# A graph network's three Chebyshev layers: rounds unrolled, the next layer's input prepared inside the last round, input packed on two halves of rows, output stored per block

## The chip, the cores and the metric

The kernel runs on one core of one Trainium2 chip. The metric is the device time of one execution in microseconds. Of the core's engines, TensorE (PE, with its weight loads shown apart as PEld), VectorE (DVE), ScalarE (ACT), GpSimd (POOL) and the queue engine SyncE (SP) all take part.

## What is computed

The graph has 3125 nodes with 64 channels. A first stage (a layer norm, a mean over the neighbours, two linear layers with batch norm) gives x. The stage that is changed is the second one: three Chebyshev layers of order 6 with the same graph, cut here to what matters.

```python
def _cheb_conv(x, W, b, row, col, norm, num_nodes):
    Tx0 = x
    out = Tx0 @ W[0]
    Tx1 = _propagate(Tx0, row, col, norm, num_nodes)   # norm-weighted sum over the edges
    out = out + Tx1 @ W[1]
    for k in range(2, W.shape[0]):
        Tx2 = 2.0 * _propagate(Tx1, row, col, norm, num_nodes) - Tx0
        out = out + Tx2 @ W[k]
        Tx0, Tx1 = (Tx1, Tx2)
    return out + b
...
h = jnp.maximum(_layernorm(x, axis=-1), 0.0)           # input of the first layer
pos = h
h = jax.nn.relu(_cheb_conv(pos, W1, b1, row, col, norm, num_nodes))
h = jax.nn.relu(_cheb_conv(h, W2, b2, row, col, norm, num_nodes))
h = jax.nn.relu(_cheb_conv(h, W3, b3, row, col, norm, num_nodes))
out = x + (h + pos)
```

## The kernel before

Earlier phases sort the edges and build a dense matrix of edge counts, `C`, in on-chip memory: 25 tiles of 125 nodes, float16. `perceptron_phase` then computes x and the first layer's input `hN`. The 25 tiles are handled in seven chunks: six of four tiles and one of a single tile (`s.chunks`, `CHUNK = 4`, `NCH = 7`).

`chebyshev_phase` (L1203) runs each layer backwards, by a Clenshaw recurrence of R = 6 rounds, r = 0 to 5. Round 0 has no propagation: it multiplies the layer's input by two of the six weight matrices. Each round from 1 to 5 propagates one vector over the graph: `main(n)` (L1279) is 25 matmuls of 500 columns (125 for the last chunk) that add up one chunk in a PSUM bank, the moving operand being `C` and the stationary one `vs`, the vector scaled and split in two float16 halves by DVE (L1469 to L1474). ACT copies one half of the sum out (L1376), DVE adds the other (`add_parts`, L1404), and TensorE turns the sum back in `combine(n)` (L1319, fp32 against an identity; 64 rows instead of 128 for the last chunk, which has one tile). DVE then finishes the chunk and splits it for the next round. `combine` of round n-2 stands inside `main(n)`, after its first eight matmuls (`lag`), and the first twenty matmuls of the next round's chunk 0 stand ahead of the end of this one (`ahead=1`).

In the even rounds 0, 2 and 4, `combine` also multiplies the layer's input by two weight matrices at once (L1307, fp32). Its stationary operand is `hTc`, the input turned so that channels lie on rows, with a row of ones below for the bias: 65 rows of 125 columns for each tile; the moving operand is `Vt`, 65 rows of 128 columns. An fp32 matmul shows in the trace as two weight loads and two passes.

Between layers, everything waits in turn. In `turn_input` (L1266) TensorE turns the new input (L944) chunk by chunk as DVE ends the last round, ACT copies it to `hTc` (L955), round 0 then multiplies all chunks (L1307), ACT copies the results to `hN` and `bB` (L1362), and DVE splits each chunk as it comes (L1469 to L1474), after a maximum over the whole input (L1488) has gone through POOL (L1255). Matmuls of round 1 start as the parts come. The rounds and layers are loops on every engine (`Fori`).

At the phase's start, the sum that the output needs is made by DVE (L1195) and stored to DRAM (`res_dram`, L1008); DVE waits for that store before its first split. It is loaded again during the last round, and `output_phase` (L1501 on) adds the last layer's output to it in two pieces (L1523) and stores two halves (L1507), in rows of 64 floats.

Of the kernel before, what the change touches and what calls it, by code (L numbers as in the profile page):

```python
# [30 lines left out]
ds = bass.ds  # L31
# [28 lines left out]
TOP = 28000.0  # L60
EPS = 1e-5
# [42 lines left out]
def place(nc, s, ctx):  # L104
# [13 lines left out]
    def run(at, end, rows):  # L118
# [38 lines left out]
    kept = run(at, c_at, [("Vt", D + 1, 3 * K * D, F32), ("stacked", P, D, F32), ("onesf", D, T, F32)])  # L157
    vecs = run(kept, c_at, [
        ("hc", T, G * D, F32), ("W1t", D, s.H, F32), ("W2t", s.H, D, F32), ("vec", P, 6, F32), ("mv", P, 8, F32),
# [7 lines left out]
        ("vs1", T, G * 2 * D, F16), ("bB", T, G * D, F32), ("hTc", D + 1, N, F32),  # L167
# [3 lines left out]
    run(vs1_at, c_at, [("res", T, G * D, F32)])  # L171

    def dram(name, shape):
# [5 lines left out]
        agg_dram=dram("agg_dram", [T, G * D]), res_dram=dram("res_dram", [T, G * D]), **tensors)  # L179
# [790 lines left out]
def perceptron_phase(nc, s, b, A, sem):  # L970
# [5 lines left out]
    hcat_made, rows_set, stacked_made = sem("hcat_made"), sem("rows_set"), sem("stacked_made")  # L976
# [7 lines left out]
    abs_made, omega_summed, res_made, res_stored = sem("abs_made"), sem("omega_summed"), sem("res_made"), sem("res_stored")  # L984
# [15 lines left out]
    with nc.Block() as block:  # L1000
        @block.sync
        def _(sp):
# [4 lines left out]
            sp.wait_ge(res_made, 1)  # L1007
            sp.dma_start(b.res_dram, b.hc[:, :]).then_inc(res_stored, 16)  # L1008

        @block.gpsimd  # L1010
        def _(pool):
            nc.gpsimd.memset(b.onesf[:, :], 1.0).then_inc(ones_set, 1)
            nc.gpsimd.memset(b.Vt[D:D + 1, :], 0.0).then_inc(rows_set, 1)
            pool.wait_ge(rows_set, 1)
# [82 lines left out]
        def _(act):  # L1097
# [22 lines left out]
            act.wait_ge(filters_in, 16 * 3 * (K + 1))  # L1120
# [25 lines left out]
        def _(dve):  # L1146
# [32 lines left out]
            dve.sem_inc(omega_made, 1)  # L1179

# [14 lines left out]
            link(nc.vector.tensor_tensor(b.hc[:, :], b.hc[:, :], b.hN[:, :], ALU.add))  # L1195
            dve.sem_inc(res_made, 1)
# [3 lines left out]
    return res_stored  # L1200


def chebyshev_phase(nc, s, b, A, sem, res_stored):  # L1203
# [5 lines left out]
    ps = b.ps  # L1209
    ones_set = sem("ones_set")  # L1210
    h_turned, h_copied, x_made = sem("x_turned"), sem("x_copied"), sem("layer_input")
    main_made, main_copied, summed = sem("main_made"), sem("main_copied"), sem("summed")
    combined, comb_used = sem("combined"), sem("comb_used")
    parts_made, max_made, max_all = sem("parts_made"), sem("max_made"), sem("max_all")
    dve_own, waited, res_in = sem("dve_own_d"), sem("waited_d"), sem("res_in")
# [3 lines left out]
    R = K  # L1219

    MB, MBANKS, PB, LB, CBK = 0, 4, 4, 6, 2

    def rounds(engine, layer, one):

        one(layer, 0, 0, 0)
        with engine.Fori(0, (R - 2) // 2) as t:
            one(layer, 1 + 2 * t, 1, t)
            one(layer, 2 + 2 * t, 0, t)
        one(layer, R - 1, 1, (R - 2) // 2)

    def is_first(r):
        return isinstance(r, int) and r == 0

    def is_last(r):
        return isinstance(r, int) and r == R - 1

    with nc.Block() as block:
# [9 lines left out]
        def _(pool):  # L1247
# [9 lines left out]
            with pool.Fori(0, 3) as layer:  # L1257
                rounds(pool, layer, one)
# [310 lines left out]
```

## Time and profile before

| | us |
|---|---|
| median of 3 runs | 1017.05 (1016.85 to 1017.13) |
| the profiled execution, its own time | 1015.17 |
| its span, first to last instruction | 1013.5 |
| TensorE busy (matmuls / weight loads) | 876.5 / 572.2 |
| VectorE busy | 681.9 |
| ScalarE busy | 310.6 |
| mean granted TensorE clock, share of full speed | 0.949 |

The Chebyshev phase runs from about 395 to 1001 us of the span. Times in the timeline are starts, in us from the first instruction, followed by the length of the merged piece. A matmul's end is modelled: spacings of starts are more reliable than lengths. "x25" counts instructions; a bracket at the end of a line tells how long the engine sat idle before it and what released it. The granted clock 1.00 is 2.4 GHz, 0.50 is 1.2 GHz.

### The profile page before, as it was taken

The numbers are of one execution on the slowest core, as the hardware profiler recorded it, in microseconds if no ns is written. First come the engines' busy times: TensorE is split into PE (matmuls) and PEld (weight loads), VectorE is DVE, ScalarE is ACT, GpSimd is POOL, SyncE is SP. The second block draws the span as 40 slices with busy tenths as digits, with TensorE's granted clock in tenths as the row PEclk, the third lists the DMA queues.
The fourth block names the chain that finished last, engine by engine and source line by source line (L and its number), as shares of the span: only waits on it lengthen the run. The fifth ranks groups of instructions, "written<-read, shape, count | busy, mean of one in ns | idle before, by whom it ended". The sixth has DMA issues, their size and how long they took to land. (4 is left out here: it accounts for less than half of the span.)

```text
span 1013.5 us, 25970 instructions
## 1 busy us (share of the span) xinstructions
PE 876.5 (86%) x9002; PEld 572.2 (56%) x9002; DVE 681.9 (67%) x1560; ACT 310.6 (31%) x722; POOL 92.3 (9%) x182
## 2 busy tenths in 40 slices
PE   2248888888886974999999989999999999999994
PEld 1147777777776544455555565555555645655642
DVE  4869999999990256766766556667665566666653
ACT  0536767767662362111111131111111411111110
POOL 3511222212205001000000000000000000000000
PEclk9999999999996565999999999999999999999997
DMA  6344544545422010000000000000000000000001
GB/s 211 94 144 144 175 138 157 162 137 174 140 97 82 9 27 33 1 1 1 1 0 0 1 1 0 0 0 0 0 0 0 1 0 0 0 0 0 0 32 32
DMA packets 37821, 50.55 MB, mean 50 GB/s; under 512 B 19327, under 2 KB 24000, under 8 KB 37777
## 3 DMA queue, kind: packets, MB, share of 16 engines
q1 hardware_dynamic: 24927, 44.13, 13.4%
q10 hardware_dynamic: 8338, 4.39, 1.5%
q0 software_dynamic: 4512, 1.51, 1.3%
q8 instruction: 19, 0.31, 0.1%
q14 instruction: 25, 0.20, 0.1%
HBM read 42.62 MB, written 7.39 MB: 49 GB/s over the span
## 5 line engine op out<-in xcount | busy, mean ns | idle before, releaser
L1291 PE MATMUL ps<-C,vs 125*128 125x500 f16 (+1 forms) x2625 | 514.7, 352 | 3.0 <-DVE vs L1474 2.9
L1291 PEld LDWEIGHTS ps<-C,vs 125*128 125x128 f16 x2625 | 241.3, 98 | 245.9 <-DVE vs L1474 6.3
L1376 ACT ACTIVATE other<-ps 64x250 f32<-64x250 f32 (+1 forms) x195 | 71.5, 367 | 475.8 <-PE ps L1291 466.7
L628 DVE TENSOR_TENSOR hot<-digits,iotas 128x2560 f16<-128x2560 f16 x125 | 184.9, 1482 | 14.8 <-PE ps L695 9.0
L1404 DVE TENSOR_TENSOR sum<-ps,other 64x250 f32<-64x250 f32 (+1 forms) x195 | 79.0, 405 | 152.9 <-ACT other L1376 150.0
L695 PE MATMUL ps<-hot 128*128 128x125 f16 x1250 | 95.7, 222 | 32.1 <-DVE hot L628 31.0
L742 ACT ACTIVATE C<-ps 125x625 f32 (+1 forms) x125 | 89.8, 719 | 71.4 <-PE ps L695 68.1
L695 PEld LDWEIGHTS ps<-hot 128*128 128x128 f16 x1250 | 76.6, 99 | 44.2 <-ACT C L742 23.0
L505 ACT ACTIVATE C<-ps 125x500 f32 (+3 forms) x175 | 88.4, 539 | 13.3 <-PE ps L484 13.3
L478 PE MATMUL ps<-hs,C 125*128 125x129 f16 x625 | 70.4, 222 | 16.0 <-ACT stageh L512 15.7
L571 POOL DMA_DIRECT2D dk<-in_dst_dram x100 | 54.7, 549 | 172.3 <-issue 172.3
L1307 PE MATMUL ps<-Vt,hTc 65*125 x450 | 60.9, 282 | 1.3 <-ACT bB L1362 1.3
L1307 PEld LDWEIGHTS ps<-Vt,hTc 65*125 65x125 f32 x450 | 57.9, 194 | 6.8 <-ACT bB L1362 1.5
L484 PE MATMUL ps<-ident,C 125*128 125x125 f16 x625 | 60.6, 219 | 0.4 <-ACT C L505 0.3
L478 PEld LDWEIGHTS ps<-hs,C 125*128 (+1 forms) x625 | 46.6, 97 | 22.4 <-issue 19.0
L1255 POOL PARTITION_ALL_REDUCE mx<-mx x18 | 6.4, 353 | 565.9 <-DVE mx L1482 493.9
L1319 PE MATMUL ps<-identf,sum 128*125 128x128 f32 (+1 forms) x210 | 42.3, 282 | 4.3 <-DVE sum L1404 4.3
L650 DVE TENSOR_TENSOR oe<-rel,iotas 128x704 f32<-128x704 f32 x50 | 44.2, 883 | 0.0
L1474 DVE TENSOR_TENSOR vs<-ua,vs 125x256 f16<-125x256 f32 (+1 forms) x105 | 41.7, 397 | 3.6
L1319 PEld LDWEIGHTS ps<-identf,sum 128*125 128x125 f32 (+1 forms) x210 | 33.9, 187 | 14.5 <-DVE sum L1404 6.4
L484 PEld LDWEIGHTS ps<-ident,C 125*128 (+1 forms) x625 | 40.2, 98 | 2.1 <-ACT C L505 0.8
L708 PE MATMUL ps<-fx,oe 128*32 128x64 f32 x2200 | 39.7, 224 | 0.0
(177 smaller groups left out, 671.2 us busy)
## 6 DMA issues: line engine op xcount, KB each, us to landing
fx<-in_edge_attr_dram SPq DMA_DIRECT2D x50, 352.0 KB, 3.7
fx<-in_edge_attr_dram SPq DMA_DIRECT2D x25, 384.0 KB, 3.9
fx<-in_edge_attr_dram SPq DMA_DIRECT2D x25, 320.0 KB, 3.7
key_dram<-keyf SPq DMA_DIRECT2D x4, 512.0 KB, 8.1
key_dram<-keyf ACTq DMA_DIRECT2D x4, 512.0 KB, 7.4
dk<-in_dst_dram POOLq DMA_DIRECT2D x50, 5.5 KB, 3.3
xa<-in_x_dram SPq DMA_DIRECT2D x1, 781.2 KB
h_dram<-xca SPq DMA_DIRECT2D x1, 781.2 KB
```

What stands on the lines that cost most here:

```text
L478: nc.tensor.matmul(b.ps[0:P, SUMS * BANK:SUMS * BANK + s.HW], b.C[:, ds(i * s.NP + k * T, P)], b.hs[:, k * s.HW:(k + 1) * s.HW], start=(k ...
L484: last = nc.tensor.matmul(b.ps[0:P, at:at + T], b.C[:, ds(i * s.NP + k * T, P)], b.ident16[0:T, 0:T], start=True, stop=True)
L505: nc.scalar.activation(b.C[:, ds(i * s.NP + k0 * T, kn * T)], b.ps[0:T, at:at + kn * T], ACT.Copy).then_inc(q.c_stored, 1)
L571: sp.dma_start(dk[:, FAT[j]:FAT[j] + n], A.dst[ds(first, P * n)].rearrange("(p c) -> p c", p=P)).then_inc(landed, 16)
L628: return nc.vector.tensor_tensor(nc_to, digit.unsqueeze(3).broadcast_to([P, blocks, 2, P, HALF]), both_iotas.unsqueeze(1).broadcast_to([P, ...
L695: last = nc.tensor.matmul(b.ps[0:P, at:at + M], o_l[:, :, h], o_m[:, :, h], start=(h == 0), stop=(h == HALF - 1))
L742: nc.scalar.activation(to, counts, ACT.Copy).then_inc(q.bt_made, 1)
L1291: last = nc.tensor.matmul(ps[:, at:at + kn * T], source[:, k * 2 * D:(k + 1) * 2 * D], b.C[:, k * s.NP + k0 * T:k * s.NP + (k0 + kn) * T], ...
L1307: last = nc.tensor.matmul(ps[0:T, lins + k * 2 * D:lins + (k + 1) * 2 * D], b.hTc[:, (k0 + k) * T:(k0 + k + 1) * T], b.Vt[:, ds(weights, 2 ...
L1319: last = nc.tensor.matmul(to, total[n % 2][0:rows, k * T:(k + 1) * T], b.identf[0:rows, 0:rows], start=True, stop=True, is_transpose=(rows ...
L1376: last = nc.scalar.activation(other[n % 2][to_row:to_row + D, 0:w], ps[row:row + D, at + k * T:at + k * T + w], ACT.Copy)
L1404: last = nc.vector.tensor_tensor(total[n % 2][row:row + D, 0:w], ps[row:row + D, at + k * T:at + k * T + w], other[n % 2][row:row + D, 0:w ...
```

## The change

Rounds and layers are written out instead of looped. The turned input is packed: `hTp` holds even tiles on rows 0 to 63 and odd tiles on rows 64 to 127, `Vt` is loaded on both halves of rows, and the two products of a pair of tiles go to two PSUM banks. Each of the two bank pairs (4, 5 and 6, 7) now holds a chunk's products, its turned sum and its turned input, and `pair_free` makes TensorE wait until all earlier contents have been read. The bias is no longer a 65th row: it is loaded to all partitions and DVE adds it in round 4. In the last round of layers 0 and 1, `turn_input` and `linear` of the next layer stand between pieces of `main`, ACT copies and DVE splits chunk by chunk there, and round 1 of the next layer starts chunk 0 and chunk 1 in pieces between them. The scale of the next layer's first split comes from a bound made at the start of the last round instead of from the input's own maximum; for layer 0 it is a constant (`LN_TOP`). At the phase's start, the turning, multiplying and copying of a chunk alternate. The residual sum stays on chip (`hc`), the last layer adds it while it clips, and SP stores each chunk as it is made; `output_phase` is gone.

```diff
-    kept = run(at, c_at, [("Vt", D + 1, 3 * K * D, F32), ("stacked", P, D, F32), ("onesf", D, T, F32)])
+    kept = run(at, c_at, [("Vt", P, 3 * K * D, F32), ("onesf", D, T, F32), ("cb", T, 3 * D, F32),
+                          ("cmax", T, 3, F32), ("hc", T, G * D, F32)])
...
-        ("vs1", T, G * 2 * D, F16), ("bB", T, G * D, F32), ("hTc", D + 1, N, F32),
+        ("vs1", T, G * 2 * D, F16), ("bB", T, G * D, F32), ("hTp", P, (G + 1) // 2 * T, F32),
...
-            sp.wait_ge(res_made, 1)
-            sp.dma_start(b.res_dram, b.hc[:, :]).then_inc(res_stored, 16)
...
+            for half in range(2):
+                for layer, (w, c) in enumerate(V):
+                    to = b.Vt[half * D:(half + 1) * D, layer * K * D:(layer + 1) * K * D]
+                    pool.dma_start(tiles3(to, D), w.rearrange("k i o -> i k o")).then_inc(filters_in, 16)
             for layer, (w, c) in enumerate(V):
-                at = layer * K * D
-
-                for r in range(K):
-                    pool.dma_start(b.Vt[0:D, at + r * D:at + (r + 1) * D], w[K - 1 - r, :, :]).then_inc(filters_in, 16)
-                pool.dma_start(b.Vt[D:D + 1, at + (K - 1) * D:at + K * D], c.unsqueeze(0)).then_inc(filters_in, 16)
-            nc.gpsimd.memset(b.stacked[:, :], 0.0).then_inc(stacked_made, 1)
-            for half in range(2):
-                pool.wait_ge(stacked_made, half + 1)
-                nc.gpsimd.affine_select(out=b.stacked[:, :], in_=b.stacked[:, :], compare_op=ALU.not_equal, fill=1.0,
-                                        base=-half * D, pattern=[[-1, D]], channel_multiplier=1
-                                        ).then_inc(stacked_made, 1)
+                pool.dma_start(b.cb[:, layer * D:(layer + 1) * D],
+                               c.unsqueeze(0).broadcast_to([T, D])).then_inc(biases_in, 16)
...
-            link(nc.vector.tensor_tensor(b.hc[:, :], b.hc[:, :], b.hN[:, :], ALU.add))
-            dve.sem_inc(res_made, 1)
...
+    MB, MBANKS, PAIRS = 0, 4, 4
+    HALFB = CHUNK // 2 * 2 * D
...
+    def lins_at(n):
+
+        return (PAIRS + 2 * (n % 2)) * BANK
+
+    def props_at(n):
+
+        return lins_at(n) + HALFB
+
+    def turned_at(n):
+
+        return lins_at(n) + BANK + HALFB
...
+            out = A.out.rearrange("(i p) c -> p i c", p=T)
+            for n, (k0, kn) in enumerate(s.chunks):
+                sp.wait_ge(out_made, n + 1)
+                sp.dma_start(out[:, k0:k0 + kn, :],
+                             tiles3(b.hc[:, k0 * D:(k0 + kn) * D], D)).then_inc(out_stored, 16)
+            sp.wait_ge(out_stored, 16 * NCH)
...
+            def pair_free(n):
+
+                for used, count in ((prop_used, props[n % 2]), (lin_used, lins[n % 2]), (h_copied, turns[n % 2])):
+                    if count:
+                        pe.wait_ge(used, count)
+
+            def turn_input(layer, n):
+                k0, kn = s.chunks[n]
+                if layer:
+                    pe.wait_ge(x_made, (layer - 1) * NCH + n + 1)
+                pair_free(n)
+                turn_rows(nc, s, b, b.hN, turned_at(n), k0, kn).then_inc(h_turned, 1)
+                turns[n % 2] = layer * NCH + n + 1
+
+            def linear(layer, r, n):
+
+                k0, kn = s.chunks[n]
+                pe.wait_ge(h_copied, layer * NCH + n + 1)
+                pair_free(n)
+                weights = layer * K * D + (K - 2 - r) * D
+                for k in range(kn):
+                    rows, tile = slice(k % 2 * D, (k % 2 + 1) * D), (k0 + k) // 2
+                    at = lins_at(n) + k % 2 * BANK + k // 2 * 2 * D
+                    last = nc.tensor.matmul(ps[0:T, at:at + 2 * D], b.hTp[rows, tile * T:(tile + 1) * T],
+                                            b.Vt[rows, weights:weights + 2 * D], start=True, stop=True)
+                last.then_inc(lin_made, 1)
+                lins[n % 2] = nth_lin(layer, r) * NCH + n + 1
...
+            def combine(layer, r, n):
+                if r % 2 == 0:
+                    linear(layer, r, n)
+                turn_sums(layer, r, n)
...
+                turn_input(0, n)
+                if n:
+                    linear(0, 0, n - 1)
+            linear(0, 0, NCH - 1)
+            for k in range(0, ready, CHUNK):
+                main(0, 1, 0, range(k, k + CHUNK))
+                main(0, 1, 1, range(k, k + CHUNK))
...
+                    for n in range(2, NCH):
+                        main(layer, r, n, range(lag))
+                        combine(layer, r, n - 2)
+                        if last_round and onward and n > 2:
+                            linear(layer + 1, 0, n - 3)
+                        if last_round and onward and n < NCH - 1:
+                            main(layer, r, n, range(lag, late))
+                            turn_input(layer + 1, n - 2)
+                            main(layer, r, n, range(late, G))
+                        else:
+                            main(layer, r, n, range(lag, G))
+                    if not last_round:
+                        combine(layer, r, NCH - 2)
+                        main(layer, r + 1, 0, range(sooner))
+                        combine(layer, r, NCH - 1)
+                        main(layer, r + 1, 0, range(sooner, ready))
+                    elif onward:
+                        after = layer + 1
+                        main(after, 1, 0, range(lag))
+                        turn_sums(layer, r, NCH - 2)
+                        turn_input(after, NCH - 3)
+                        main(after, 1, 0, range(lag, sooner))
+                        linear(after, 0, NCH - 3)
+                        turn_input(after, NCH - 2)
+                        turn_sums(layer, r, NCH - 1)
+                        main(after, 1, 1, range(lag))
+                        linear(after, 0, NCH - 2)
+                        turn_input(after, NCH - 1)
+                        main(after, 1, 1, range(lag, sooner))
+                        linear(after, 0, NCH - 1)
+                        main(after, 1, 0, range(sooner, ready))
+                        main(after, 1, 1, range(sooner, ready))
...
+            def copy_input(layer, n):
+                k0, kn = s.chunks[n]
+                act.wait_ge(h_turned, layer * NCH + n + 1)
+                rows, w, at = min(kn, 2) * D, (kn + 1) // 2 * T, turned_at(n)
+                nc.scalar.activation(b.hTp[0:rows, k0 // 2 * T:k0 // 2 * T + w], ps[0:rows, at:at + w],
+                                     ACT.Copy).then_inc(h_copied, 1)
+
+            def copy_linear(layer, n):
+
+                k0, kn = s.chunks[n]
+                act.wait_ge(lin_made, nth_lin(layer, 0) * NCH + n + 1)
+                if layer:
+                    act.wait_ge(x_seen, (layer - 1) * NCH + n + 1)
+                elif n == 0:
+                    act.wait_ge(res_made, 1)
+                for later, to in enumerate(bs):
+                    last = nc.scalar.activation(by_lin(to[:, k0 * D:(k0 + kn) * D], kn), lin_of(n, kn, later), ACT.Copy)
+                    last.then_inc((b_copied, lin_used)[later], 1)
...
+                copy_input(0, n)
+                if n:
+                    copy_linear(0, n - 1)
+            copy_linear(0, NCH - 1)
...
+                        if 2 <= n < NCH - 1:
+                            copy_linear(after, n - 2)
+                        if 1 <= n < NCH - 2:
+                            copy_input(after, n - 1)
+                    for n in range(NCH - 3, NCH):
+                        copy_input(after, n)
+                        copy_linear(after, n)
...
+                    if r == R - 2:
+                        c = b.cb[:, layer * D:(layer + 1) * D].unsqueeze(1).broadcast_to([T, kn, D])
+                        dve.wait_ge(lin_used, done)
+                        link(nc.vector.tensor_tensor(tiles3(later, D), tiles3(later, D), c, ALU.add))
...
+                if layer == L - 1:
+                    res = chunk(b.hc, n)
+                    nc.vector.scalar_tensor_tensor(res, ua, 0.0, res, ALU.max, ALU.add).then_inc(out_made, 1)
+                    return
+                nc.vector.tensor_scalar(chunk(b.hN, n), ua, 0.0, None, ALU.max).then_inc(x_made, 1)
+                dve.wait_ge(x_made, layer * NCH + n + 1)
+                nc.vector.tensor_reduce(b.mxp[:, NCH + n:NCH + n + 1], chunk(b.hN, n), AX.X,
+                                        ALU.max).then_inc(x_seen, 1)
...
+            nc.vector.tensor_tensor(b.hc[:, :], b.hc[:, :], b.hN[:, :], ALU.add).then_inc(res_made, 1)
+            link(nc.vector.memset(b.mx[:, 1:2], LN_TOP))
+            link(nc.vector.tensor_scalar(bound, spread(0, 0), LN_TOP, None, ALU.mult))
+            scales()
+            for n in range(NCH):
+                split_linear(0, n)
...
+                    if onward or not last_round:
+                        next_bound(layer, r)
...
+                    for n in range(NCH):
+                        if 0 < n < NCH - 1:
+                            add_parts(layer, r, n + 1)
+                        finish(layer, r, n)
+                        if last_round and onward and n:
+                            split_linear(layer + 1, n - 1)
+                    if last_round and onward:
+                        split_linear(layer + 1, NCH - 1)
```

## Rows read from the trace of the kernel before

**Rows 1.** The page: busy time of each engine in us, share of the span, instructions.

```profile
PE 876.5 (86%) x9002; PEld 572.2 (56%) x9002; DVE 681.9 (67%) x1560; ACT 310.6 (31%) x722; POOL 92.3 (9%) x182
```

**Rows 2.** Timeline of TensorE (start, length, line, operands), rounds 3 and 4 of layer 0.

```profile
520.22 3.54 PE L1291 MATMUL ps<-C,vs 125*128 125x500 f16 x16
523.69 0.43 PE L1319 MATMUL ps<-identf,sum 64*125 64x64 f32 x2
524.05 9.03 PE L1291 MATMUL ps<-C,vs 125*128 125x500 f16 x42
532.71 1.06 PEld L1307 LDWEIGHTS ps<-Vt,hTc 65*125 65x125 f32 x8
532.91 1.04 PE L1307 MATMUL ps<-Vt,hTc 65*125 x8
533.79 0.38 PE L1319 MATMUL ps<-identf,sum 128*125 128x128 f32 x2
```

**Rows 3.** Groups by line and shape, whole span: count | busy us, mean ns of one | idle before.

```profile
L1307 PEld LDWEIGHTS ps<-Vt,hTc 65*125 65x125 f32 x450 | 57.9, 194 | 6.8 <-ACT bB L1362 1.5 <-issue 0.5
```

**Rows 4.** Timeline of TensorE from layer 1's last round into layer 2.

```profile
791.81 4.19 PE L1291 MATMUL ps<-C,vs 125*128 125x500 f16 x25
...
804.18 5.79 PE L1307 MATMUL ps<-Vt,hTc 65*125 x48
...
815.54 9.03 PE L1291 MATMUL ps<-C,vs 125*128 125x500 f16 x42 [0.34 <-DVE vs L1474]
```

**Rows 5.** Timeline, the same two marks at the first boundary, layer 0 into 1.

```profile
589.99 4.19 PE L1291 MATMUL ps<-C,vs 125*128 125x500 f16 x25
...
614.98 9.02 PE L1291 MATMUL ps<-C,vs 125*128 125x500 f16 x42
```

**Rows 6.** Timeline of DVE behind the second boundary: split of one chunk to the next.

```profile
807.50 0.42 DVE L1469 TENSOR_REDUCE mxp<-hN 125x1 f32<-125x256 f32 x1
...
809.10 0.41 DVE L1469 TENSOR_REDUCE mxp<-hN 125x1 f32<-125x256 f32 x1
```

**Rows 7.** Timeline from the perceptron's end through the first layer's start.

```profile
392.73 1.83 DVE L1195 TENSOR_TENSOR hc<-hc,hN 125x1600 f32<-125x1600 f32 x1
...
396.11 5.65 PE L944 MATMUL ps<-identf,hN 125*128 125x125 f32 x26 [13.70 <-PEq L1346]
...
401.70 5.79 PE L1307 MATMUL ps<-Vt,hTc 65*125 x48
402.87 0.38 ACT L1362 ACTIVATE hN<-ps 125x256 f32<-125x256 f32 x1 [0.25 <-PE ps L1307]
403.15 0.38 ACT L1362 ACTIVATE bB<-ps 125x256 f32<-125x256 f32 x1
...
413.14 9.03 PE L1291 MATMUL ps<-C,vs 125*128 125x500 f16 x42 [0.34 <-DVE vs L1474]
```

**Rows 8.** Timeline of the perceptron: one period of turning, multiplying and copying.

```profile
338.89 1.21 PE L944 MATMUL ps<-identf,hc 125*128 125x125 f32 x4
...
340.03 2.03 PE L1060 MATMUL ps<-hT,W1t 64*128 64x500 f32 x2
340.14 0.76 ACT L955 ACTIVATE hT<-ps 64x250 f32<-64x250 f32 x2 [0.47 <-PE ps L944]
342.00 0.93 PEld L944 LDWEIGHTS ps<-identf,hc 125*128 125x128 f32 x4 [1.46 <-issue]
```

**Rows 9.** Stretches of that time: busy time of each engine, then PEclk, DMA share, GB/s.

```profile
338.00:340.00 2.00, 2.00 (x6) 0.93 (x4) 0.22 (x1) 0.68 (x1) 0.00 (x0) 0.50 0.00 0
```

**Rows 10.** Timeline of the end, and an earlier store of 31.2 KB with what followed it.

```profile
1000.86 0.19 DVE L1457 TENSOR_SCALAR hN<-ua 125x64 f32<-125x64 f32 x1
...
1002.40 0.28 SPq L1507 DMA_DIRECT2D out_dram<-res  x1
...
311.48 0.28 ACTq L551 DMA_DIRECT2D agg_dram<-stagef  x1
313.84 0.34 SPq L1003 DMA_DIRECT2D agg<-agg_dram  x1
```

More of the change, by code:

```diff
@@ L60 @@
 TOP = 28000.0
+LN_TOP = 8.0
 EPS = 1e-5
@@ new lines, in turn_sums @@
+            def turn_sums(layer, r, n):
+                k0, kn = s.chunks[n]
+                q = nth(layer, r)
+                pe.wait_ge(summed, q * NCH + n + 1)
+                if r % 2:
+                    pair_free(n)
+                half = (kn + 1) // 2
+                for k in range(half):
+                    both = k + half < kn
+                    rows = P if both else D
+                    to = tiles3(ps[0:T, props_at(n):props_at(n) + 2 * half * D], half * D)
+                    to = to[:, 0:1 + both, k * D:(k + 1) * D]
+                    last = nc.tensor.matmul(to, total[n % 2][0:rows, k * T:(k + 1) * T],
+                                            b.identf[0:rows, 0:rows], start=True, stop=True, is_transpose=(rows == P))
+                last.then_inc(prop_made, 1)
+                props[n % 2] = q * NCH + n + 1
@@ new lines, in _ @@
+            for layer in range(L):
+                for r in range(1, R):
+                    if r > 1:
+                        main(layer, r, 1, range(ready))
+                    main(layer, r, 0, range(ready, G))
+                    main(layer, r, 1, range(ready, G))
+                    last_round, onward = r == R - 1, layer + 1 < L
+                    for n in range(2, NCH):
[30 more added lines that the diff above has]
+                        main(after, 1, 1, range(sooner, ready))
+                    else:
+                        turn_sums(layer, r, NCH - 2)
+                        turn_sums(layer, r, NCH - 1)
@@ new lines, in copy_main @@
+            def copy_main(layer, r, n):
+                k0, kn = s.chunks[n]
+                q = nth(layer, r)
+                act.wait_ge(main_made, q * NCH + n + 1)
+                if q * NCH + min(n, 1) * (n - 1):
+                    act.wait_ge(summed, q * NCH + min(n, 1) * (n - 1))
+                at, half = (MB + n % MBANKS) * BANK, (kn + 1) // 2
+                pieces = [(0, D, 0)] + [(D, 0, half)] * (kn > 1)
+                for to_row, row, k in pieces:
+                    w = min(half, kn - k) * T
+                    last = nc.scalar.activation(other[n % 2][to_row:to_row + D, 0:w],
+                                                ps[row:row + D, at + k * T:at + k * T + w], ACT.Copy)
+                last.then_inc(main_copied, 1)
@@ L1407, in add_parts, with chunk @@
                 last.then_inc(summed, 1)
-            def one(layer, r, odd, pair):
-                target, first_round, last_round = bs[odd], is_first(r), is_last(r)
-                done = (layer * R + r) * NCH
-                start = 0 if first_round else in_first + pair * (in_odd + in_even) + (0 if odd else in_odd)
-                chain.turn(layer * in_layer + before + start)
-                column = layer * K + r
-                if not first_round:
+            def chunk(tensor, n):
+                k0, kn = s.chunks[n]
+                return tensor[:, k0 * D:(k0 + kn) * D]
```

377 lines of the change are left out of this document (137 added, 240 removed).

## The prediction

> **What bounds the kernel now.** I read the page first: TensorE is busy for 876.5 of the span's 1013.5 us [rows 1]. The chain of waits on the page is of no use here, since it holds only the last two additions. So I read the timeline of TensorE in three kinds of stretch. Inside a layer it never rests: 42 main matmuls take 8.86 us from start to start, 0.211 each [rows 2], and the same pace returns after every `combine`. There only TensorE's own work counts, and DVE's and ACT's costs nothing as long as it keeps up. Between layers TensorE has nothing left to propagate, and turns and multiplies the whole new input alone [rows 4, 5]. At the phase's start and end it waits for others altogether [rows 7, 10]. The change touches all four places, so I sum them apart, in us of the profiled execution: 1015.17 for a span of 1013.5. The median of the runs is 1.88 above that; I add the sum to the median.
>
> **The end.** The last result stands at 1000.86 + 0.19 = 1001.05 [rows 10], the span ends at 1013.5: 12.45 us for two additions and two stores of 3125 rows in all. Afterwards six stores have left before the last chunk, under TensorE's work. What remains behind the last result is the clip that also adds (some 0.3 more on DVE, for three chunks whose clips run in the tail), a store's issue of 0.28, and the landing of a small store: an earlier one of 31.2 KB, just what the last chunk has, was followed by the next phase 2.1 us after its issue ended [rows 10]. The store before it has 500 rows; 3125 took 10.5 us from 1002.68 to about 1013.2, less some 2 of latency 2.7 ns a row, so it adds about 1. Together 3.7 us: **8.7 gained** (7.5 to 9.5).
>
> **The two layer boundaries.** Before: I count from the end of main work on chunk 5. At the second boundary that is 791.81 + 17 x 0.211 = 795.39 (the piece of 25 holds 17 of chunk 5 and the first 8 of chunk 6). Main runs at full pace again at 815.54, with sixteen matmuls of round 1 done (3.37) and chunk 6's 25 short ones (1.38): 20.15 - 4.75 = 15.4 us that are not main work. At the first boundary it is 589.99 + 3.58 to 614.98, less 4.75: 16.7 [rows 4, 5].
>
> After, the same tasks stand between main matmuls. Turning is 26 passes and an fp32 pass costs 0.11 (eight from 532.91 to 533.79) [rows 2]: 2.85. The turned sums of chunks 4 to 6 are 0.22, 0.22 and 0.45. The products are six groups of four tiles and one tile; their price is the next part's, 0.88 a group by my choice, 0.5 for the single one: 5.8. Following the program's order with these prices, TensorE is held once, about 0.5, where `turn_sums` of chunk 6 needs the bank pair that ACT is still copying chunk 4's products from. Sum: 10.0. DVE has two sum halves, four finishing and four splitting operations for a chunk, about 0.42 each with a split 1.6 long [rows 6]: 4.1 us against TensorE's period of 25 x 0.211 and more, so it keeps up, and the last two splits end before the twenty-first matmul of chunk 0 asks for them. The new bound (ten tiny DVE operations and the POOL step) falls where DVE has time. **Gain 5.4 + 6.7 = 12.1** (8.1 with the products at 1.21 a group).
>
> **The products inside rounds 2 and 4.** There are 36 groups of four tiles in the three layers; a single tile joins a turned sum that has 64 rows already, at nothing. Today a group's eight passes cost 0.88 and its loads run ahead under main work [rows 2]. Two things change. First, 64 rows instead of 65. Of this the trace has one case: the turned sum of the last chunk. Sixteen main matmuls from 520.22 end at 523.60, and main goes on at 524.05: 0.45 for two passes that should cost 0.22, and its loads start only with it [rows 2]. So going into 64 rows and out again costs 0.23; a group followed by an fp32 turn has one more load (0.11) that cannot run ahead: 0.33. The Trainium skill, TensorEngine Tiling (Array Packing), section Key Properties, says that a change of tiling mode drains TensorE; the 0.23 agrees with that rule, which speaks against the change.
>
> Second, the halves may run beside each other. The trace shows no pair of matmuls on different halves, so I bound it. If none overlap, a group is 0.88 + 0.33 = 1.21. If the second pass of each tile runs beside the first of the next, eight steps become five: 0.55 + 0.33 = 0.88, no change. I take this end: eight weight loads of 0.194 [rows 3] would need 1.55 one after another and took 1.06 [rows 2], so loads overlap already within one set of rows. It is a lean, not proof. **0** (up to 11.9 lost). The bias on DVE is one operation of 0.42 more in round 4, with the parts of chunk 5 and 6 ready some 2 us before they are asked for; hidden.
>
> **The phase's start.** Before, DVE's last addition ended at 392.73 + 1.83 and TensorE began 1.55 later; round 1 was at full pace at 413.14 with sixteen done, in effect at 413.14 - 3.37 = 409.8 [rows 7]. After, the addition moves beside TensorE: it begins at 394.2, and DVE's wait for the stored sum goes as well. But the order is new: turning chunk n+2 waits in `pair_free` for ACT's copy of chunk n's products, which waits for those, and so on: a ring, where before all turns and then all products ran back to back. Behind the waiting turn stand all further products and every main matmul. The nearest rows are the perceptron's ring of turn, copy, product, copy. There four passes and the change to the product took 1.14 (338.89 to 340.03), the copy began 1.25 after the first load [rows 8], and the granted clock was 0.50, 1.2 GHz, in this two-microsecond stretch and in the six behind it [rows 9]. At this clock a pass costs 5.65 / 26 = 0.217 [rows 7]. A period of the new ring is then the turn 1.14, five steps of products to the copy 1.47, two copies 0.66 (403.15 + 0.38 - 402.87), 0.06 back: 3.33. First copy done at 4.1, four periods, then the last turn and two products, 2.65: 20.1 us, to 414.3. The main matmuls then start at the low clock; before, it lasted 5.6 us from the first pass to the faster ones at 401.70 [rows 7], at half pace, so 2.5 lost. In effect 416.8: **6.9 lost** (10.9 if halves don't overlap; 2.6 gained if the clock is high throughout).
>
> **No effect.** The filters are loaded by six transfers in place of 21; their readers start tens of microseconds into the perceptron, and TensorE works on the degrees meanwhile. Unrolling saves branches that the trace shows nobody waiting for.
>
> **Sum.** -8.7 - 12.1 + 0 + 6.9 = -13.9: 1017.05 - 13.9 = **1003.1**.
>
> **The rivals.** *The halves don't overlap.* Then each group pays its change of mode for nothing: 11.9 in the rounds, boundaries give 8.1, the start costs 10.9: -8.7 - 8.1 + 11.9 + 10.9 = +6.0, **1023.0**, slower. For it: loads and matmuls are the same length, 0.11, so one load path alone would set the pace; against it, the overlapped loads of rows 2 and 3. It decides the sign from 1.11 a group on, since the 0.33 between the ends is worth 19.9 in all. The Trainium skill, TensorEngine Tiling (Array Packing), Key Properties, says that different tiles load and multiply in parallel; by that rule the forecast holds, and no row here shows it.
>
> *The start doesn't go slow.* If TensorE is granted 2.4 GHz in the ring, its period is about 2.1 and the start gains 2.6 instead: **993.6**. For it: full clock came during dense fp32 passes before [rows 7]; against it: the perceptron's ring stayed low [rows 9].
>
> *The waits move in.* If turn, copy, product, copy and split of the last chunks don't hide under the forty main matmuls of the boundary, each boundary keeps about one such chain, 0.6 + 0.4 + 0.9 + 0.7 + 1.6 = 4.2 plus handoffs: 9 lost, **1012**. For it: DVE reads what ACT copies in strict order, so one late copy holds all; against it: in my walk each is ready 1 to 3 us early.
>
> **How the numbers follow.** Chances: forecast 0.52, no overlap 0.28, fast start 0.10, waits 0.10. A difference under 0.2%, about 2 us, can't be told from none here. The first, third and nearly all of the fourth are faster, 0.67; cases between 1015 and 1019 lie mostly between forecast and first rival, 0.07; slower 0.26. Bounds about the forecast are -5 and +9; to leave out no more than 0.2 the range takes in the fast start and the near part of the first rival: 993 to 1022.
>
> **What would show it.** Rounds 2 and 4: the start-to-start time of a product group, 0.9 or 1.2, against 0.88. Start: the granted clock from 394 to 415 and the time of the first steady main matmul, about 417. Boundaries: TensorE without idle over 0.5 us and the clock at 1.00. End: 3.7 us from the last result. I am wrong if a group with its changes of mode costs far less than 0.88, if the ring is shorter than I make it, or if the boundaries still stall.

## The result, and the profile after

The changed kernel takes 993.31 us (median of 4 runs, 992.13 to 994.8) against 1017.09 for the kernel before beside it: a ratio of 0.9765, 95% interval 0.9748 to 0.9782. That is 23.8 us, where 13.9 were forecast: inside the range, but 10 us below the forecast. The profiled execution took 992.13 us, with a span of 990.3.

The profile page, busy time of each engine and the granted clock in 40 slices (to set beside [rows 1]):

```profile
PE 868.0 (88%) x9002; PEld 549.0 (55%) x9002; DVE 686.6 (69%) x1594; ACT 303.8 (31%) x704; POOL 81.7 (8%) x162
PEclk9999999999997565699999999999999999999999
```

TensorE is busy for 8.5 us less, and the span is 23.2 shorter; so most of the gain is idle time of TensorE that went. To see where, I cut both timelines of TensorE at the same events: the input `hN` of the phase is ready, then the first turned sum of rounds 1 and 5 of each layer, then the end. These are differences of start times (us):

| stretch | before | after | gained | forecast |
|---|---|---|---|---|
| up to `hN` ready | 392.69 | 391.70 | 1.0 | 0 |
| `hN` ready to turned sums of round 1 | 29.31 | 32.55 | -3.2 | -6.9 |
| rounds 1 to 5 within a layer, three times | 151.28 | 150.35 | 2.8 | 0 |
| first boundary, round 5 to next round 1 | 50.55 | 43.27 | 7.3 | 6.7 |
| second boundary | 49.29 | 43.26 | 6.0 | 5.4 |
| turned sums of the last round 5 to the end | 37.82 | 28.46 | 9.4 | 8.7 |
| sum | | | 23.2 | 13.9 |

The first line can't be put down to the change: over the kernels below, all of which have it, the first turn wanders between 391.9 and 394.4.

The rounds. Timeline of TensorE, rounds 1 and 2 of layer 0 (to set beside [rows 2]):

```profile
450.58 9.03 PE L1302 MATMUL ps<-C,vs 125*128 125x500 f16 x42
459.54 0.70 PE L1285 MATMUL ps<-Vt,hTp 64*125 64x128 f32 x8
460.17 0.48 PE L1320 MATMUL ps<-identf,sum 128*125 128x128 f32 x2
460.49 5.43 PE L1302 MATMUL ps<-C,vs 125*128 125x500 f16 x25
465.86 0.70 PE L1285 MATMUL ps<-Vt,hTp 64*125 64x128 f32 x8
```

A group of four tiles' products (eight passes) runs from 459.54 to 460.17: 0.63, where it was 0.88 [rows 2]. By a change of mode I mean that TensorE goes from matmuls on 128 rows to matmuls on 64 rows, or back. Idle time stands around the group: 42 main matmuls at 0.211 end at 459.44, so 0.10 passes ahead of the group, and the turned sums behind it take 0.32 instead of 0.22. Together 0.83 a group; e8 and e2 show that a part of the 0.63 belongs to the changes of mode too. From group to group it is 6.32 us; before it was 6.37.

The start. Timeline of TensorE, then stretches of 2 us (length, busy time of PE, PEld, DVE, ACT, POOL with counts, granted clock, DMA):

```profile
392.25 2.04 PE L945 MATMUL ps<-identf,hN 125*128 125x125 f32 x8 [10.81 <-PEq L1001]
394.22 1.22 PE L1285 MATMUL ps<-Vt,hTp 64*125 64x128 f32 x8
396.20 1.22 PE L945 MATMUL ps<-identf,hN 125*128 125x125 f32 x4 [0.76 <-ACT bB L1401]
...
399.32 1.22 PE L945 MATMUL ps<-identf,hN 125*128 125x125 f32 x4 [0.76 <-ACT bB L1401]
...
410.88 13.53 PE L1302 MATMUL ps<-C,vs 125*128 125x500 f16 x58
424.25 0.38 PE L1320 MATMUL ps<-identf,sum 128*125 128x128 f32 x2
```

```profile
394.00:396.00 2.00, 1.44 (x10) 0.92 (x8) 0.81 (x7) 0.89 (x3) 0.00 (x0) 0.50 0.04 12
...
410.00:412.00 2.00, 2.00 (x11) 1.09 (x10) 1.02 (x4) 0.89 (x4) 0.00 (x0) 0.50 0.00 0
412.00:414.00 2.00, 2.00 (x8) 0.82 (x7) 1.77 (x9) 0.00 (x0) 0.29 (x1) 0.70 0.00 0
```

The ring is there: each turn waits 0.76 for ACT's second copy, the period is 399.32 - 396.20 = 3.12, and the granted clock is 0.50 (1.2 GHz) until main matmuls have run. TensorE begins 0.55 behind `hN` instead of 3.42, which gives 2.9 us; from the first turn to the turned sums it needs 32.00 instead of 25.89, which takes 6.1.

A boundary, the first. Timeline of TensorE from layer 0 into layer 1 (to set beside [rows 5]):

```profile
574.60 0.38 PE L1320 MATMUL ps<-identf,sum 128*125 128x128 f32 x2
...
607.06 0.40 PE L1320 MATMUL ps<-identf,sum 64*125 64x64 f32 x2 [0.32 <-ACT bB L1401]
...
612.37 5.66 PE L1302 MATMUL ps<-C,vs 125*128 125x500 f16 x26
617.87 0.38 PE L1320 MATMUL ps<-identf,sum 128*125 128x128 f32 x2
```

One hold of 0.32 is all that is left of the waits; it stands at the same place of the second boundary. The clock differs too. In the changed kernel the granted clock is 1.00 all through both boundaries. In the kernel before it is 0.50 from 605.9 to 612.7 at the first boundary and from 800.4 to 803.9 at the second; one stretch of 1 us of each, the clock being the third number from the end:

```profile
606.00:607.00 1.00, 1.00 (x7) 1.00 (x6) 0.92 (x3) 0.37 (x2) 0.00 (x0) 0.50 0.00 0
801.00:802.00 1.00, 1.00 (x7) 1.00 (x7) 0.00 (x0) 0.96 (x3) 0.00 (x0) 0.50 0.03 8
```

In that kernel the 26 turns of the second boundary took 4.81 us (799.37 to 804.18) and those of the first, at the full clock, 3.55 (597.55 to 601.10).

The end. Timeline of DVE and of SP's queue (to set beside [rows 10]):

```profile
985.37 2.37 SPq L1247 DMA_DIRECT2D out_dram<-hc  x3
...
987.21 0.22 DVE L1548 SCALAR_TENSOR_TENSOR hc<-ua,hc 125x64 f32<-125x64 f32 x1
```

The last result is there at 987.43, the last store is issued by 987.74, and the span ends 2.87 behind the result; before it was 12.45.

### The profile page after: what moved, and what is told of

It is laid out like the page before. It is cut to its first block, busy times and chain, and to the rows that moved or that the text cites. A ratio compares the mean times of both kernels' runs of the same rounds, so it can differ in the third digit from the quotient of the medians.

```text
span 990.3 us, 24783 instructions
## 1 busy us (share of the span) xinstructions
PE 868.0 (88%) x9002; PEld 549.0 (55%) x9002; DVE 686.6 (69%) x1594; ACT 303.8 (31%) x704; POOL 81.7 (8%) x162
## 4 chain that ended last, share of the span: by engine, by line
PE 58%; DVE 1%; ACT 1%; issue 1%
PE ps L1302 49%; PE ps L1285 4%; PE ps L1320 3%; PE ps L945 1%; DVE sum L1485 1%; ACT other L1414 0%; ACT hN L1401 0%; ACT bB L1401 0%; DVE ua L1545 0%; DVE ua L1523 0%; DVE hc L1548 0%
## 5 line engine op out<-in xcount | busy, mean ns | idle before, releaser
L696 PE MATMUL ps<-hot 128*128 128x125 f16 x1250 | 95.7, 222 | 32.3 <-DVE hot L629 31.2
L1523 DVE TENSOR_TENSOR ua<-ps,gv 125x256 f32<-125x256 f32 (+1 forms) x105 | 41.2, 393 | 36.4 <-PE ps L1320 35.9
L1320 PE MATMUL ps<-identf,sum 128*125 128x128 f32 (+1 forms) x210 | 45.0, 295 | 2.3 <-DVE sum L1485 1.1
L1285 PE MATMUL ps<-Vt,hTp 64*125 64x128 f32 x450 | 45.4, 313 | 0.0
L1285 PEld LDWEIGHTS ps<-Vt,hTp 64*125 64x125 f32 x450 | 32.9, 198 | 18.5 <-issue 16.3
```

Of the source, the lines that this page charges most:

```text
L696: last = nc.tensor.matmul(b.ps[0:P, at:at + M], o_l[:, :, h], o_m[:, :, h], start=(h == 0), stop=(h == HALF - 1))
L1285: last = nc.tensor.matmul(ps[0:T, at:at + 2 * D], b.hTp[rows, tile * T:(tile + 1) * T], b.Vt[rows, weights:weights + 2 * D], start=True, s ...
L1320: last = nc.tensor.matmul(to, total[n % 2][0:rows, k * T:(k + 1) * T], b.identf[0:rows, 0:rows], start=True, stop=True, is_transpose=(rows ...
```

## The experiments

Three questions: do the halves of rows really work side by side (e1, e2, e8); what does the start's new order cost, and is it the clock (e3, e6, e7, e9); what of the other gains is due to placement (e4, e5). Theory throughout: products on different halves overlap and so pay for their change of mode, the start loses by its ring, the boundaries gain by hiding work under mains, the end by early stores. e1, e2, e3 and e6 ran on one chip (kernel before 1015.75 us), e4, e5, e7 and e8 on another (1016.67), e9 on the second again (1016.95).

**e1: all even tiles of a group first, then all odd ones.**

```diff
-                for k in range(kn):
+                for k in sorted(range(kn), key=lambda k: k % 2):
```

> The changed kernel with one edit: in a product group the two tiles of the upper half of rows come first, then the two of the lower half, instead of alternating. Theory (halves run beside each other, and that alone makes a group short): neighbours now share a half, so only the seam in the middle can overlap. A group in rounds 2 and 4, 0.635 us from its first pass to the turned sums in the changed kernel, becomes 0.85 to 1.07; over 48 groups under the full clock that is 10 to 21 us, with the six groups of the start at the low clock 13 to 26 in all: 1006 to 1019. Rival (64-row products are quick by themselves, with no overlap): no change, 993.

994.84 us, ratio 0.9795 (0.9778 to 0.9811). Timeline of TensorE, and the weight loads of that group in the first 0.1 us (count, ns, first and last start):

```profile
460.70 0.71 PE L1285 MATMUL ps<-Vt,hTp 64*125 64x128 f32 x8
461.34 0.48 PE L1320 MATMUL ps<-identf,sum 128*125 128x128 f32 x2
```

```profile
L1285 PEld LDWEIGHTS ps<-Vt,hTp x2: 180/180/180, 460.7 to 460.7; 64*125 64x125 f32 x2
```

The group stays at 0.64, the period at 6.33, and two loads still start at once. My expectation missed: between these two orders inside a group there is no difference (of the 1.5 between the profiled spans, 1.0 stands ahead of the phase). Either the two halves run ahead of each other beyond program order, or 64-row products are quick by themselves. e8 tells these apart.

**e8: every product on rows 0 to 63.**

```diff
-                    rows, tile = slice(k % 2 * D, (k % 2 + 1) * D), (k0 + k) // 2
+                    rows, tile = slice(0, D), (k0 + k) // 2
```

> Every product of the next input with the weights reads rows 0 to 63, for the odd tiles too (so the odd tiles' products are those of other data). Theory, the two halves of TensorE's rows work side by side: with one half alone the eight products of a group follow one another. A group that took 0.64 us in the changed kernel then takes 0.9 to 1.2 us, the period of rounds 2 and 4 rises from 6.32 to 6.6 to 6.9 us (72 such groups: +20 to +40 us), the ring at the start goes from a period of 3.1 to about 4 us (+3 us), and the whole stands at 1010 to 1030 us. Rival, a product on 64 rows is quick by itself and the halves need not work side by side: group 0.64 us, period 6.3 us, 993 us.

1020.21 us (1019.2 to 1022.93), ratio 1.004 (1.0027 to 1.0054): the whole gain is gone. (That text counted 72 full groups in the rounds; there are 36.) Timeline of TensorE, the same group:

```profile
466.20 1.14 PE L1285 MATMUL ps<-Vt,hTp 64*125 64x128 f32 x8
467.27 0.48 PE L1320 MATMUL ps<-identf,sum 128*125 128x128 f32 x2
467.59 5.44 PE L1302 MATMUL ps<-C,vs 125*128 125x500 f16 x25
472.95 1.14 PE L1285 MATMUL ps<-Vt,hTp 64*125 64x128 f32 x8
```

On one half the group takes 1.07, with the same 0.32 behind it; the period is 6.75. Its eight passes start one by one: the second 0.21 behind the first, the others 0.11 apart, the turned sum 0.20 behind the last. In the changed kernel they start in four pairs, with the same spacings from pair to pair and 0.01 inside a pair; so the overlap is complete, four steps of 0.11 in place of eight. In e1 they start in the same four pairs (460.70 and 460.71 the first), though its program has four passes of one half ahead: no two passes on one half start together in e8, so the halves do run ahead of program order. By the table's cuts, rounds 1 to 5 of a layer take 155.5 instead of 150.35 (15.5 in three layers), the start 6.1 more, the boundaries 2.6 more each: 26.8 of the 27.3 between the two profiled spans. So the overlap is real and worth all of the change's net gain.

**e2: every product on all 128 rows** (so it adds up both tiles of a pair).

```diff
                     at = lins_at(n) + k % 2 * BANK + k // 2 * 2 * D
+                    rows = slice(0, P) if kn > 1 else rows
```

> The changed kernel with every product of a full chunk taken over all 128 rows, so that TensorE neither changes its mode nor has two halves to overlap. Each product then adds both tiles of a pair, so the output is changed; the number and width of passes is the same. Theory (overlap saves about as much as the two changes of mode cost): a group goes back to 0.88 but loses the 0.2 to 0.4 of its edges, so from the main matmul before it to the turned sums it is 0.02 to 0.1 longer than now: 1 to 5 us over 48 groups, and 2 to 4 more at the start, where eight passes at the low clock replace four steps: 996 to 1002. Rival (no cost at the edges; the group is simply shorter): 0.25 more a group, 12 us, and 4 at the start: about 1009.

Timeline of TensorE:

```profile
465.48 1.04 PE L1286 MATMUL ps<-Vt,hTp 128*125 128x128 f32 x8
466.35 0.38 PE L1321 MATMUL ps<-identf,sum 128*125 128x128 f32 x2
466.57 5.44 PE L1303 MATMUL ps<-C,vs 125*128 125x500 f16 x25
471.84 1.04 PE L1286 MATMUL ps<-Vt,hTp 128*125 128x128 f32 x8
```

Without a change of mode nothing passes at the edges (466.35 to 466.57 is 0.22), and the group takes 0.87, its passes 0.11 apart throughout, both as in the kernel before. The period is 6.36 (465.48 to 471.84). e8 has as many passes one after another and 6.75, so the two changes of mode cost 0.39 a group: 0.10 ahead of it, 0.20 inside it (behind the first pass and behind the last), 0.10 in the turned sums. The partner on the other half then saves 0.43 (6.75 to 6.32). In a layer's rounds the halves (0.63 + 0.20) and the full array (0.87) are nearly even. The median is 992.88 us, less than either text expected. The profiled execution took 1002.45 us, 10.3 more than the changed kernel's: 2.3 in the rounds, 2.0 at the boundaries, 4.2 in the start (ring 3.67), 1.8 ahead of it. The other four took 992.41 to 995.25, with a mean granted clock of 0.958 to 0.959 where the profiled one has 0.950: that difference led to e9.

**e3: at the start all turns first, in the banks of the mains, then all products.**

```diff
...
             for n in range(NCH):
                 turn_input(0, n)
-                if n:
-                    linear(0, 0, n - 1)
-            linear(0, 0, NCH - 1)
+            for n in range(NCH):
+                linear(0, 0, n)
...
```

> The changed kernel with the first layer's start without its ring: all seven chunks are turned first, into the four PSUM banks that main matmuls don't use yet, copied, and then multiplied back to back. Theory (the ring of turn, copy, product, copy sets the start): 26 turning passes of 0.217, then seven groups of about 1.2 at the low clock, 14 us from the first turn to the first main matmul instead of 18.6, so 4 to 5 us less: 988 to 989. Rival (DVE's seven splits of 1.57, or the additions ahead of them, set the start): under 1.5 us less, 992 to 993.

983.81 us (982.12 to 986.97), ratio 0.9694 (0.9673 to 0.9715): 9.5 us below the changed kernel's median (7.2 by the ratios to the kernel before), and more gained than either text expected. Timeline of TensorE and stretches:

```profile
391.93 5.15 PE L945 MATMUL ps<-identf,hN 125*128 125x125 f32 x26 [10.82 <-PEq L1001]
397.01 1.14 PE L1290 MATMUL ps<-Vt,hTp 64*125 64x128 f32 x16
...
402.04 12.40 PE L1307 MATMUL ps<-C,vs 125*128 125x500 f16 x58
414.27 0.38 PE L1325 MATMUL ps<-identf,sum 128*125 128x128 f32 x2
```

```profile
394.00:396.00 2.00, 2.00 (x12) 2.00 (x11) 0.56 (x3) 1.05 (x3) 0.00 (x0) 0.53 0.00 0
396.00:398.00 2.00, 2.00 (x25) 1.67 (x23) 0.00 (x0) 1.33 (x5) 0.00 (x0) 1.00 0.00 0
```

From the first turn to the turned sums it is 22.3 us instead of 32.0. TensorE works without a gap on the 26 turns, the clock is whole when they end, and it stays so. The changed kernel's ring, with the clock that stays low in it, costs 9.7 us.

**e6: the ring, with TensorE kept at work ahead of it** by 34 matmuls whose result nobody reads.

```diff
+WARM = 34
...
                 last.then_inc(a2_turned, 1)
+            for _ in range(WARM):
+                nc.tensor.matmul(ps[:, 5 * BANK:5 * BANK + 4 * T], b.C[:, 0:P], b.C[:, 0:4 * T], start=True, stop=True)
```

> The changed kernel with 34 main-sized matmuls into an unused PSUM bank at the end of the perceptron's TensorE work, while DVE does the second layer norm; their results are not read. Theory (the low clock doubles every pass of the start, and the full clock lasts through the ring once TensorE enters it busy): the granted clock is 1.00 at 392 and stays; the ring's period of 3.13 becomes 1.9 to 2.1, seven periods and the first mains give 6 to 9 us: 984 to 987. Rival (the clock falls again inside the ring, since TensorE rests in every period): 0 to 3 us less, 990 to 993.

990.59 us (989.28 to 991.95), ratio 0.9752 (0.9736 to 0.9768). Timeline of TensorE and stretches:

```profile
398.56 0.71 PE L946 MATMUL ps<-identf,hN 125*128 125x125 f32 x4 [0.76 <-ACT bB L1404]
...
400.66 0.71 PE L946 MATMUL ps<-identf,hN 125*128 125x125 f32 x4 [0.76 <-ACT bB L1404]
...
403.28 1.22 PE L946 MATMUL ps<-identf,hN 125*128 125x125 f32 x4 [0.76 <-ACT bB L1404]
...
406.40 0.68 PE L946 MATMUL ps<-identf,hN 125*64 125x125 f32 x2 [0.76 <-ACT bB L1404]
```

```profile
400.00:402.00 2.00, 1.34 (x10) 1.22 (x12) 1.53 (x4) 0.99 (x3) 0.00 (x0) 0.83 0.02 4
402.00:404.00 2.00, 1.24 (x9) 0.94 (x7) 0.98 (x4) 0.66 (x2) 0.00 (x0) 0.50 0.00 0
```

At 2.4 GHz the ring's period is 2.10; then the clock falls inside the ring and it is 3.12 again (403.28 to 406.40). Warming alone doesn't last; the theory of a start that would stay whole fell.

**e7: e3 and the dummies of e6 together.**

> All turns of the start first, then all products, then the mains, and 34 dummy matmuls ahead of the start that keep TensorE at work while it would idle. Theory, the slow stretch that is left in the start costs TensorE's time: the clock is whole from the first turn on, and the way from the first turn to the first turned sums falls from 22.3 us (turns first, without the dummies) to 19 to 20 us: 980 to 982 us. Rival, the copies or the splits set the pace of this start: 22 us, 983 to 985 us.

982.16 us (981.52 to 982.74), ratio 0.966 (0.9644 to 0.9676). Timeline of TensorE:

```profile
394.38 3.27 PE L946 MATMUL ps<-identf,hN 125*128 125x125 f32 x26 [2.28 <-PEq L1002]
397.58 1.14 PE L1293 MATMUL ps<-Vt,hTp 64*125 64x128 f32 x16
...
414.84 0.39 PE L1328 MATMUL ps<-identf,sum 128*125 128x128 f32 x2
```

First turn to turned sums is 20.5, down 1.9 from e3 and all of it in the turns (5.08 to 3.20). That is close to the theory's 19 to 20 and off the rival's 22; its profiled execution begins the turns 2.5 later, though, and the intervals of the two ratios overlap, so the total doesn't settle whether e7 beats e3. Both beat the changed kernel clearly.

**e9: all 128 rows in the start's products only** (these add up both tiles of a pair).

```diff
+                    rows = slice(0, P) if kn > 1 and nth_lin(layer, r) == 0 else rows
```

> Only at the phase's start the products of the next input run over all 128 rows (so these products are sums over both tiles of a pair); in the rounds and at the boundaries they keep their halves. When all products ran over 128 rows, the profiled execution had a ring of period 3.67 us and a mean granted clock of 0.950, and the other four executions were 7 to 10 us shorter at 0.958 to 0.959. Theory, the same ring is granted either level of the clock: then some executions of this kernel stand near 996 us at 0.950 and some near 985 us at 0.959, and in a profile at 0.959 the ring's period is 2.1 to 2.4 us. Rival, the shorter executions had the same slow ring and saved their time elsewhere: all executions here stand at 995 to 998 us at 0.950.

Three executions took 997.41 to 999.31 us with a mean granted clock of 0.947 or 0.948, one took 990.46 with 0.959. The profiled one is of the three: its ring has period 3.67 (398.89 to 402.56) at clock 0.50. So one kernel falls on either level, as the theory said, though the better one stands 5 us above what I expected. No trace of that execution exists, so that the ring is where its time goes stays an inference.

**e4: the next layer's turning, products, copies and splits behind the last round**, with the turns in the banks of the mains and main matmuls after all products. Core of the edit:

```diff
...
-                        if last_round and onward and n > 2:
-                            linear(layer + 1, 0, n - 3)
...
+                        for n in range(NCH):
+                            turn_input(after, n)
+                        for n in range(NCH):
+                            linear(after, 0, n)
...
```

> The next layer's input is turned, multiplied, copied and split behind the last round instead of inside it; nothing is left out. Theory, the boundary gained because this work hides its waits among the last round's mains: apart, all turns and all products take about 10 us (the start of the kernel whose turns all go first took 10.1 us from the first turn to the first main), and the first turns wait about 2 us for the last rows; the boundary (first turned sums of the last round to those of the next layer's first round) goes from 43.3 to 49 to 51 us, twice, and the whole stands at 1004 to 1009 us. Rival, it is TensorE's time that counts and this work costs the same in either place, but for the one wait for the last rows: 45 us a boundary, 996 to 998 us.

998.03 us (997.6 to 998.44), ratio 0.9819 (0.9803 to 0.9836): 4.7 us above the changed kernel's median (5.5 by the ratios), and the rival was nearer. Timeline of TensorE, first boundary, and a stretch of the second:

```profile
598.60 0.43 PE L1325 MATMUL ps<-identf,sum 64*125 64x64 f32 x2 [1.40 <-DVE sum L1475]
598.95 3.30 PE L945 MATMUL ps<-identf,hN 125*128 125x125 f32 x26
602.18 1.14 PE L1290 MATMUL ps<-Vt,hTp 64*125 64x128 f32 x16
...
607.53 12.40 PE L1307 MATMUL ps<-C,vs 125*128 125x500 f16 x58
```

```profile
796.00:798.00 2.00, 2.00 (x11) 2.00 (x11) 0.51 (x3) 0.94 (x3) 0.00 (x0) 0.50 0.00 0
```

By the table's cuts the boundaries are 45.24 and 46.87, against 43.27 and 43.26: 2.0 and 3.6 lost. Turning and products behind one another take 8.6, and inside the round they take TensorE's time too. The second boundary loses 1.6 more, and there the turns run at the low clock (4.9 instead of 3.3). So of the boundaries' 13.3, placement inside the round gave 5.6, the 1.6 of the low clock among them; the other 7.7 came with what e4 still has: quicker products, no maximum over the whole input to wait for, eight main matmuls for each split instead of four, and a clock that is 1.00 at the first boundary. e2, whose groups take the 0.87 of the kernel before, is 1.0 longer at each boundary than the changed kernel (44.26), so the quicker products are worth about 2 in both together. The runs don't separate the rest.

**e5: one store of everything behind the last block.**

```diff
-                sp.wait_ge(out_made, n + 1)
...
+            sp.wait_ge(out_made, NCH)
+            sp.dma_start(out, tiles3(b.hc[:, :], D)).then_inc(out_stored, 16)
```

> The output is stored by one transfer behind the last block instead of one for each block. Theory, the end gained because only the last block's store is left open behind the last result: from the last result to the end 2.9 us becomes 11 to 12.5 us (12.45 us in the kernel before), and the whole stands at 1001 to 1004 us. Rival, the gain at the end came from the shorter last round, not from the stores: 993 to 995 us.

1000.79 us (999.71 to 1003.29), ratio 0.9851 (0.983 to 0.9872). Timeline, DVE and SP's queue:

```profile
987.65 0.23 DVE L1546 SCALAR_TENSOR_TENSOR hc<-ua,hc 125x64 f32<-125x64 f32 x1
987.90 0.29 SPq L1246 DMA_DIRECT2D out_dram<-hc  x1
```

The span ends at 998.5, 10.6 behind the last result instead of 2.87. So 7.75 of the end's 9.4 are the stores' early start. The other 1.6 stays gained in e5 too, whose DVE work ends with the last block as in the changed kernel, without the two additions of `output_phase`.

## Why the prediction was inside its range and 10 us off

The mechanisms were right in kind at the end, the boundaries and the start, the start being wrong in size above all; the price of a product group was nearly right as a sum of two wrong terms. Point by point:

- **The end**, 8.7 forecast, 9.4 measured. I gave 3.7 us behind the last result and it is 2.87; e5 shows that the stores' placement carries it.
- **The boundaries**, 12.1 forecast, 13.3 measured. The one hold that I walked out, about 0.5 at `turn_sums` of chunk 6, is there, 0.32. But e4 shows that less than half of this gain (5.6) is the hiding that the change's words suggest.
- **The price of a product group**, 0.88 with its changes of mode, is the step that failed in kind: "eight steps become five". The halves overlap wholly and eight steps become four: 0.63 against 1.07 on one half (e8). The changes of mode cost 0.39, not 0.33. The sum is 0.44 + 0.39 = 0.83, so two errors partly cancelled. That the sum came so near 0.88 is luck, and the rounds gained 2.8 where I put 0: 0.05 for each of 24 groups; 0.09 for each of the 12 groups of chunks 4 and 5, which took 0.93 before and not 0.88; and in each of the six pairs of rounds 0.08 of a hold in the odd one, where the turned sum of chunk 5 waits for DVE's sum. In the rounds these leave nothing for the unrolled loops. The Trainium skill, TensorEngine Tiling (Array Packing), section Key Properties, says that tiles load and multiply in parallel and that a change of mode drains TensorE; the pairs of starts in the changed kernel, single in e8, agree with the first and the 0.39 around and inside a group, absent in e2, with the second.
- **The start**, 6.9 lost by forecast, 3.2 measured, is the term that was mis-sized most. The ring and its low clock are as told. But TensorE began 0.55 behind `hN`, where I had 1.5; the first turn to the first main took 18.6, not 20.1, since the period is 3.13 and not 3.33; and the mains' cold stretch lost 1.1 (13.37 for 58 mains against 12.23 in e3), not 2.5.
- **Ahead of the phase** 1.0 is inside the wander of the first turn (391.9 to 394.4), so no run shows it to be the change's.

The differences add up: 0.7 + 1.2 + 2.8 + 3.7 + 1.0 = 9.4, but for rounding the 23.2 - 13.9 of the table.

The rivals. *The halves don't overlap* was priced at 1023.0; e8, which makes it true, gives 1020.21, slower than the kernel before. Its price was right to 3 us, and its terms stand too: against the kernel before, the rounds lose 12.7 (11.9 by the text), the start 9.3 (10.9), and the boundaries gain 8.1 (8.1). The sign of this change hung on that one question. *The start doesn't go slow* would have given 993.6, and the result is 993.31, but not by that way: the clock is 0.50 all through the ring. A total that meets a rival's number proves nothing about its mechanism. *The waits move in* didn't happen. No run takes apart the unrolled loops, the constant scale and the residual sum that stays on chip.

## What to carry to other kernels

Price an operation that changes the array's row mode with its edges and with its partner on the other half; here the edges cost 0.39 (6.75 in e8 against 6.36 in e2 a period) and the partner saved 0.43 (6.75 against 6.32), so little is left, and without a partner the change is a loss. Work that alternates with another engine's copies belongs under dense matmuls (the boundaries) and not in a stretch that has nothing else (the start): there all turns first, then all products, took 9.7 us less. Cut both timelines at the same events before explaining a total: here one term was better by 3.7 and another by 2.8, and the total alone met a rival's.

## What the runs showed of the hardware that I had not expected

- Products on different halves ran side by side in both orders tried: 0.63 alternating and 0.64 with the two even tiles ahead of the two odd ones, against 1.07 on one half. In e1 the second half's first pass starts 0.01 behind the first half's, ahead of three passes that stand before it in the program.
- Going to 64 rows and back cost 0.39 a group, half of it inside the group where the group's neighbours don't show it.
- The clock fell from 1.00 to 0.50 inside the ring of e6 after 34 dense matmuls had brought it up, though TensorE's longest idle from the dummies to the fall was 1.06 us.
- One kernel gets either clock from execution to execution: mean 0.947 and 0.959 in e9, 0.950 and 0.959 in e2, with 7 to 10 us between them.
